# Copying the transposed layer-norm tiles out of PSUM on VectorE instead of ScalarE

## The diff under test

The copy of `ln_ph` to `hf` moves to VectorE, with its wait for the transposes and its semaphore. The two waits on `ev_slot`, of ScalarE and of TensorE, stay where they are and now follow VectorE's count.

```diff
                     ev_tr = tev()
-                    ph.wait("scalar", ev_tr)
-                    ev_slot[sl] = ph.op("scalar", lambda h, t=t, sl=sl: h.copy(
+                    ph.wait("vector", ev_tr)
+                    ev_slot[sl] = ph.op("vector", lambda h, t=t, sl=sl: h.tensor_copy(
                         out=_ap(hf, t * 128,
                                 [(NDCH * S, 128), (S, NDCH), (1, 128)]),
-                        in_=p_h[:, sl * DM: sl * DM + DM]), inc="s")
+                        in_=p_h[:, sl * DM: sl * DM + DM]), inc="v")
                 ph.emit()
```

## The program it belongs to

```python
def _layernorm(x, axis=-1, eps=1e-5):
    m = jnp.mean(x, axis=axis, keepdims=True)
    v = jnp.var(x, axis=axis, keepdims=True)
    return (x - m) / jnp.sqrt(v + eps)

x = x + 0.5 * ffn(_layernorm(x))   # 2 shared experts of 512, 16 routed of 256, top 2
x = x + attn(_layernorm(x))        # 16 heads of 64, relative bias, softmax, gated output
x = x + 0.5 * ffn(_layernorm(x))   # the same weights again
```

## Baseline

| quantity | before |
|---|---|
| time, median of 2 runs | 3762.57 us (3755.28 to 3769.87) |
| profiled execution: time | 3765.65 us |
| profiled execution: span of the slowest core | 3764.1 us |
| spans of the 8 cores | 3723.8 to 3764.1 us |
| busy share: PE, DVE, ACT, POOL | 73%, 29%, 27%, 5% |
| mean granted TensorE clock of the slowest core | 0.874 |
| `ln_ht` activation (L313), 48 times | 59.6 us busy, 1242 ns each |
| transposes (L322), 384 times | 48.6 us busy; 193.5 us idle before them, until L313 |
| copy to `hf` (L329), 48 times | 48.6 us busy, 1012 ns each; 59.9 us idle before it, until L322 |
| granted clock, stretch 2750 to 2810 us (mostly the third layer norm) | 0.50 |

### Its profile

One profiled execution on the slowest core, in us unless ns is written; L12 is line 12 of the kernel. 1 busy time (PEld: TensorE's weight loads), 2 busy tenths in 40 slices (PEclk: granted clock), 3 DMA queues, 4 the chain that ended last, 5 costly groups with the idle time before them and its releaser, 6 DMA issues. The chain is left out here.

```text
span 3764.1 us, 36251 instructions; the slowest of 8 cores (3723.8 to 3764.1 us)
## 1 busy us (share of the span) xinstructions
PE 2741.8 (73%) x12680; PEld 1176.0 (31%) x12680; DVE 1105.5 (29%) x2412; ACT 1015.2 (27%) x1035; POOL 173.2 (5%) x265
## 2 busy tenths in 40 slices
PE   0235666999999826676776776666626999999996
PEld 0112222444444412222222222223312444444443
DVE  2331100313213114444444444442223213031220
ACT  2300000101101045565566566551131101010110
POOL 0011100000000000110110110010000000000000
PEclk9567888999999958887887887889957999999998
DMA  3069977645455323233233332231105455464655
GB/s 114 2 98 162 178 148 164 194 140 182 150 161 187 95 30 54 60 61 59 55 61 59 55 61 51 48 58 17 17 0 138 154 160 187 156 167 143 174 154 179
DMA packets 207457, 407.87 MB, mean 108 GB/s; under 512 B 59904, under 2 KB 109312, under 8 KB 207120
## 3 DMA queue, kind: packets, MB, share of 16 engines
q1 hardware_dynamic: 96080, 316.24, 28.0%
q0 software_dynamic: 101968, 52.61, 13.3%
q10 hardware_dynamic: 9232, 36.70, 3.1%
HBM read 405.00 MB, written 40.37 MB: 118 GB/s over the span
## 5 line engine op out<-in xcount | busy, mean ns | idle before, releaser
L560 PE MATMUL f_p<-hf,f_wgu 128*128 128x512 bf16 x2560 | 602.0, 390 | 127.8 <-DMA f_wgu<-wu_r 89.0
L637 PE MATMUL f_p<-f_pall,f_wdb 128*128 128x512 bf16 x2560 | 575.2, 388 | 61.5 <-DMA f_wdb<-wd_r 38.7
L571 PE MATMUL f_p<-hf,f_wgu 128*128 128x512 bf16 x2560 | 578.6, 379 | 0.0
L1097 ACT ACTIVATE at_pexp<-at_ps,at_ngm 128x1024 bf16<-128x1024 f32 x512 | 532.2, 1112 | 112.9 <-PE at_ps L1066 99.9
L1117 DVE TENSOR_TENSOR at_pt<-at_pexp,at_e 128x512 bf16<-128x512 bf16 x1024 | 383.8, 420 | 244.5 <-ACT at_pexp L1097 216.2
L591 ACT ACTIVATE f_gs<-f_p 128x1024 bf16<-128x1024 f32 x160 | 163.8, 1024 | 1064.1 <-PE f_p L560 1064.1
L1046 PE MATMUL at_ppr<-at_pt,at_vtm 128*65 128x512 bf16 x1024 | 348.1, 457 | 77.8 <-DVE at_pt L1117 77.6
L560 PEld LDWEIGHTS f_p<-hf,f_wgu 128*128 128x128 bf16 x2560 | 254.7, 100 | 449.8 <-issue 165.7
L637 PEld LDWEIGHTS f_p<-f_pall,f_wdb 128*128 128x128 bf16 x2560 | 253.7, 100 | 383.0 <-issue 96.9
L599 DVE TENSOR_TENSOR f_t<-f_p,f_bc 128x1024 f32<-128x1024 f32 x128 | 156.8, 1225 | 700.4 <-PE f_p L571 700.4
L571 PEld LDWEIGHTS f_p<-hf,f_wgu 128*128 128x128 bf16 x2560 | 250.5, 98 | 302.0
(11 more groups left out here) (106 smaller groups left out, 1385.3 us busy)
## 6 DMA issues: line engine op xcount, KB each, us to landing
f_wgu<-wbf_scr SPq DMA_DIRECT2D x140, 1024.0 KB, 5.7
f_wdb<-wbf_scr SPq DMA_DIRECT2D x140, 512.0 KB, 3.6
f_bc<-comb_scr SPq DMA_DIRECT2D x128, 256.0 KB, 6.2
wbf_scr<-f_wgu SPq DMA_DIRECT2D x20, 1024.0 KB, 8.3
at_e<-etab_scr SPq DMA_DIRECT2D x32, 608.0 KB, 4.7
at_e<-etab_scr ACTq DMA_DIRECT2D x32, 608.0 KB, 4.4
wbf_scr<-f_wdb SPq DMA_DIRECT2D x20, 512.0 KB, 5.5
xt<-x ACTq DMA_DIRECT2D x1, 8192.0 KB, 40.3
```

Source lines behind the costliest of these rows:

```text
L560: pg=pg, tb=tb: h.matmul(pg[:, mc * 512: mc * 512 + 512], wgu[buf][:, c * 256 + mc * 128: c * 256 + mc * 128 + 128], hf[:, c * S + tb * TB ...
L571: pu=pu, tb=tb: h.matmul(pu[:, mc * 512: mc * 512 + 512], wgu[buf][:, 2048 + c * 256 + mc * 128: 2048 + c * 256 + mc * 128 + 128], hf[:, c ...
L637: mc=mc, po=po, col=col, u=u: h.matmul(po[:, col: col + 512], wdb[buf][:, mc * 1024 + dch * 128: mc * 1024 + dch * 128 + 128], p_all[:, u ...
L1097: hh=h_: h.activation(out=pexp[:, (q % 2) * 2048 + half_i * 1024: (q % 2) * 2048 + half_i * 1024 + 1024], in_=p_s[:, half_i * 1024: half_i ...
```

## Measured

Change in run time: -2.2%.

The changed kernel took 3695.31 us (median of 12 executions) against 3770.28 us (median of 10) for the kernel before. The ratio is 0.9776, 95% interval 0.9742 to 0.9810. It leaves out, of both kernels, the executions in which one die ran at a lower granted clock than the other, so it is not the quotient of the two medians. The profiled execution took 3688.38 us, with a span of 3686.8 us on its slowest core, against 3765.65 and 3764.1 us before.

What follows compares the result with a forecast made beforehand. Each layer norm was taken as bound by a chain of single steps; overlapping two tiles cuts 54.5 us to 27.7, saving 26.8 us a phase, 80 us in three. Forecast 3682 us, 2.1% less, range 3665 to 3698.

Steps and rivals of the forecast that it cites:

- A chain of single steps, not an engine, bounds the layer norm: Layer norms: normalize, transpose and copy follow one another, 3.40 us a tile, and the second slot is never used.
- The copy on VectorE takes 0.688 us: Layer norms: the moved copy takes 0.688 us, as VectorE already needs for a bf16 PSUM tile of the same size.
- The feared 1.225 us: Layer norms: the strided write to hf slows the copy to 1.225 us; loop 3.87 us, gain some 67 us, total 3695.
- The loop of a slot is 3.33 us for two tiles: Layer norms after the change: 1.39 + 1.10 + the copy + about 0.15 to hand back, or 1.66 us a tile.
- The first term: Loop of a slot in the layer norms: 1.39 us to the transposes.
- the last: Loop of a slot in the layer norms: about 0.15 us to hand the slot back after the copy.
- 26.8 had been put down: Gain of each layer norm: from 54.5 us for sixteen tiles to 27.7, so 26.8 us, and 80 us in three.
- What a layer norm loses, the total loses one for one: Nothing of the next phase starts before a layer norm's last copy ends, so the total shortens by the same time.
- A busier TensorE may be granted its higher clock within the layer norm, some 10 us more: Layer norms: at a higher TensorE clock the transposes shorten and some 10 us more go.
- A lower clock in the phases behind could make the kernel slower: 3% lower clock over TensorE's 2742 us costs some 82 us; with slow copy about 3778 us; slower by over 2%: 0.01.

## Review

### Why the prediction was right, and where its terms were off

The main cause of the measured gain, 2.2% or some 80 us, is that two tiles of a layer norm now overlap. Before, ScalarE normalized a tile, waited for TensorE's transposes, copied that tile out and only then began the next, 3.40 us a tile; now two tiles take 3.39 us. The three layer norms became 78.3 us shorter, and the rest of the kernel stayed as it was within its scatter. With the copy on VectorE but both tiles forced through one slot the kernel took 0.9988 of the time before (interval 0.9964 to 1.0012). With the copy still on ScalarE, only issued one tile later, it took 0.986 (0.9816 to 0.9904), which is 55 us less in the layer norms.

- **A chain of single steps, not an engine, bounds the layer norm.** Right. After the change that chain is the loop of one slot: with a third slot for the normalized and the transposed tile the layer norm fell again, from 27.7 to 19.2 us up to the start of its last copy, and only then did ScalarE, which started a tile every 1.13 us without a gap, become the limit.
- **The copy on VectorE takes 0.688 us.** Right: 0.692 us in all 48, with the destination in 8 runs of 128 elements, 4096 bytes apart. The row that it was taken from was another copy of the same kernel, of the same size, from a bf16 PSUM tile into bf16. The feared 1.225 us of operations on 1024 float32 elements did not come. The Trainium skill (VectorE: DVE Perf Modes, "Why PSUM operands drop a tier") says that a PSUM operand limits VectorE to two elements a cycle at most, and one for float32. By its formula in the section on the TRN2 errata, (120 + 1024 / 2) cycles at 0.96 GHz, an estimate is 0.66 us; the trace's 0.692 lies 5% above it.
- **The loop of a slot is 3.33 us for two tiles.** Slightly too short. It measured 3.39 us: 1.49 to the transposes, 1.11 to the copy, 0.69 for the copy and 0.10 to hand back. The first term had been read as 1.39 from the kernel before, and the last put at 0.15. In the first layer norm, two of the seven loops also took 3.71 and 3.57 us: in one ScalarE started 0.3 us later than in the others, in the other the transposes began 0.17 us later, and the trace names no cause for either. So a layer norm took 28.4 us on average up to the end of its last copy and not 27.7; it gained 26.1 us, where 26.8 had been put down.
- **What a layer norm loses, the total loses one for one.** Right as far as scatter lets one see. The next phase again began only after the last copy, by about 0.9 us. The layer norms were 78.3 us shorter, and the median span of the eight cores fell by 73.8 us in one execution of the changed kernel and by 84.1 us in another; between these two the attention phase alone differs by 13 us. Averaged over the executions side by side on one chip it fell by 80.5 us.
- **A busier TensorE may be granted its higher clock within the layer norm, some 10 us more.** It did not happen with two slots: granted clock 0.50 throughout all three layer norms, transposes 1.01 us for 8. It did with three slots, 0.93 to 0.99 in the later part of the first layer norm, with 0.61 us for 8. There it could gain hardly anything, since ScalarE set the pace.
- **A lower clock in the phases behind could make the kernel slower.** Not seen: mean granted clock 0.880 to 0.886 over the cores after, 0.871 to 0.880 before. That mean rises by itself when stretches at 0.50 get shorter: taking 77 us at 0.50 out of 3750 us at 0.876 gives, as an estimate, 0.884, which is the level measured.

The forecast of 3682 us (2.1% less) lay close to the line of 2% less, and the measured ratio's interval, 0.9742 to 0.9810, does as well. The steps were read from the trace, and the largest miss among them was the loop, 2% short; which side of that line the result falls on was not to be known, since the 78 us of the layer norms are 2.1% of 3762.

### What to carry to other kernels

Two buffers give no overlap if the engine that fills one also empties it and its program order puts the emptying of tile t ahead of the filling of tile t+1. Look in the timeline for a repeating chain in which no two engines are busy together; its gain is then counted by the loop of a slot divided by the number of slots, with each engine's own pace as the floor. Here the loop of 3.39 us gives 3.39, 1.70 and 1.13 us a tile for one, two and three slots, against a floor of 1.13 on ScalarE, or 2.23 when ScalarE keeps the copy. Measured were 3.40, 1.70 and 1.13.

Moving work to a faster engine was worth nothing by itself (0.9988 of the time before, with one slot); reordering it was worth 55 us without moving it, and the move gave the next 22 since it took the copy out of ScalarE's 2.23 us. A third slot, of 2 KB a partition in SBUF and in PSUM, was worth 25.5 us more.

### What the runs showed of the hardware that was not expected

- From the start of the normalizing to the first transpose it took 1.38 to 1.39 us with the copy on ScalarE, and 1.49 us with the copy on VectorE, in the tiles that reuse a slot. The first tile of the changed kernel, which waits for ScalarE alone, took 1.38 us (140.52 to 141.90). In the slower case TensorE waits for two semaphores, ScalarE's and VectorE's, where one count served for both before. That the second wait costs the 0.10 us, though its event is long past, fits all these cases but was only argued, not tried alone.
- Two normalizing activations of 1.24 us each, back to back, took 2.37 us, and 15 took 17.09: 1.13 us from start to start, since one begins before the last has ended. An engine's pace is to be read from starts, not from the duration of one. Counted so, the 16 tiles in 18.24 us of the first layer norm are (18.24 - 1.24) / 15 = 1.133 us a tile; 15 of these, 1.49 us to the last tile's transposes and 0.71 to its copy make the 19.2 us that a layer norm took with three slots. At 1.24 a tile it would have been 20.8.
- The copy on ScalarE took 1.012 us after a wait and 0.990 us in a row behind another operation.
